# A two-layer decoder kernel: residual additions and the D*u term moved into TensorE's accumulations

## The chip, the cores and the metric

The kernel runs on one Trainium2 chip, on 8 cores that do the same work on different sequences and exchange nothing. The metric is the device time of one execution in microseconds (us), that of the slowest core.

## What is computed

The input is x, 32 sequences of 64 positions with 128 features; a core takes four sequences. Two pre-norm layers follow one another. In outline:

```
x = x + mamba(layernorm(x))
x = x + cross_attention(layernorm(x), ctx, mask)
x = x + moe(layernorm(x))                  # 8 experts, top 2, silu
x = x + causal_attention(layernorm(x))
x = x + cross_attention(layernorm(x), ctx)
x = x + moe(layernorm(x))                  # 8 experts, top 2, relu
```

The first of these is where the change has its larger part:

```
u = silu(conv(x @ in_proj)[u half] + conv_b)
delta = softplus(...); h = exp(delta * a) * h + delta * b * u;  y = sum_n h * c
y = y + u * D_param
y = y * silu(x_gate)
return y @ out_proj_w
```

All inputs and outputs are f32. layernorm subtracts the mean and divides by the root of the variance plus 1e-5, without weights.

## The kernel before

A core's 256 positions form two **streams** of 128 (t = 0 and 1); a tile of a stream is 128 positions by 128 features, or its transpose. Each stream passes through the whole decoder. The five engines are TensorE (PE), the vector engine (DVE), ScalarE (ACT), GpSimd (POOL) and SyncE (SP), which only issues the loads and stores. `program(t)` writes a stream's steps down in order; a step may have a part on several engines under one name. Each engine's queue is in order, and the table `TURNS` says for each engine how many steps of stream 0, then of stream 1, then of stream 0 again it takes in turn, so the interleaving of the streams is a list of numbers. Waits between engines are semaphores; a wait stops everything behind it on its engine.

Steps that the prediction speaks of, with the line of their instruction in the profile:

- The scan has 8 steps of 2 states each. A step s has `decay` (ACT, four exponentials, L863), `inflow` (DVE, L1113, writes PSUM), `scan` (DVE, L1124), `weigh` (POOL, L1011, for stream 1 with an addition, L1014; the last step is split between POOL, L1008, and DVE's `weigh_last`, L1101) and `add` (PE, sums the weighed states in PSUM bank 0 of the stream by products with the identity). Decays, states and weighed states lie in rings of three, so scan s waits for weigh s-3.
- Before a stream's scan DVE splits b and c into bf16 parts (L1136 to L1157) and forms `delta` (L1167) and `du` (L1171) from a softplus on ACT (L876 to L880).
- `skip` (DVE, L1146) sets y_sum to u * D_param for both streams. After the scan `sum_y` (L1192) adds the scan's PSUM sum, `gate_y` (L1198) multiplies by the gate, PE's `gate_y` makes the output projection in two products, and `mix` (L1202) adds the residual x_in and writes x_mix.
- A layer norm l is `stats` (L1085), `spread_of` (mean and variance, L1089), the root on POOL (`stats`, L988, 0.55 us), `norm` (DVE, L1093, writes xn), a transpose on PE (L522) and a copy to xT on ACT (L840). For l = 1, 3, 4 POOL's `norm` (L996) adds the next block's output bias into the residual and signals `biased`.
- `context` makes the keys and values of the second cross attention: products on PE, V_1 on DVE (L1186), the wide keys Kx on POOL (L1036).
- Both attentions of layer 1 end in `turn_out` (a transpose, L760, and ACT's copy, L921) and `out1`: one product on PE, then DVE's addition to x_res (L1296), which layer norms 4 and 5 read.
- The experts are `up` (four products, 128x128) and `down` (two or four products); DVE adds each weighted result to x_res (L1364).

`WARM` lists **fills**: products of a bf16 tile of 512 columns with itself, ahead of named PE steps, whose result nobody reads. An f32 product of 128x128 leaves two records in the trace, a fill one.

## Time and profile before

| | us |
|---|---|
| median of 3 runs | 160.22 (159.90 to 160.37) |
| the profiled execution | 160.44 |
| its span, slowest core | 158.7 |
| spans of the 8 cores | 157.4 to 158.7 |
| PE busy / DVE / ACT / POOL, share of the span | 90% / 68% / 51% / 32% |
| granted TensorE clock, all cores | 1.00 |

The profiled execution's own time holds the span of the slowest core and what lies around it, here 1.7 us. An engine's share says how long it was occupied over the whole span; which engine holds the others up changes from stage to stage. "Idle before" in a timeline row is the time in which the engine stood still ahead of that row, with the instruction that released it.

### The profile page before, as it was taken

To read this page: it belongs to the slowest core of one execution; us is meant where nothing else is said; L and a number is where in the kernel's file an instruction comes from. 1 tells how busy PE (TensorE), PEld (TensorE's weight loads), DVE (VectorE), ACT (ScalarE), POOL (GpSimd) and SP (SyncE) were. 2 spreads that over 40 slices of the span, in tenths; PEclk is the share of its full clock that TensorE was granted. 3 is DMA by queue.
4 is the path that set the end of the run, shared out by engine and by line. 5 is a ranking of instruction groups with operands and counts; after the bars stand their busy time and mean duration, and the time that the engine had idled before them with its cause. 6 is when DMAs were issued, how large, how long until landed. Compare 5 with 4: busy or idle time off the path is not lost.

```text
span 158.7 us, 3633 instructions; the slowest of 8 cores (157.4 to 158.7 us)
## 1 busy us (share of the span) xinstructions
PE 143.5 (90%) x1384; PEld 116.5 (73%) x1393; DVE 108.5 (68%) x292; ACT 81.7 (51%) x227; POOL 51.4 (32%) x75
## 2 busy tenths in 40 slices
PE   6996899987997996999999999979899899999993
PEld 2474767875673785989996799666478778798993
DVE  2279967998799997449837947566776664376452
ACT  3197699829778780265541293271345343064300
POOL 6201353850797953323832133613000200100000
PEclk9999999999999999999999999999999999999999
DMA  6699999999200000000000000000000000000001
GB/s 97 188 318 331 363 327 308 384 293 349 88 0 0 6 0 0 4 0 0 4 4 2 0 0 4 2 0 4 0 0 4 0 0 2 4 0 0 4 0 33
DMA packets 2339, 12.40 MB, mean 78 GB/s; under 512 B 393, under 2 KB 1042, under 8 KB 1810
## 3 DMA queue, kind: packets, MB, share of 16 engines
q1 hardware_dynamic: 2320, 12.17, 24.1%
q8 instruction: 11, 0.18, 0.5%
q14 instruction: 6, 0.05, 0.1%
q10 hardware_dynamic: 2, 0.00, 0.0%
HBM read 12.04 MB, written 0.13 MB: 77 GB/s over the span
## 4 chain that ended last, share of the span: by engine, by line
PE 48%; issue 23%; DVE 13%; ACT 6%; POOL 4%; DMA 4%; POOLq 0%; SPq 0%; DVEq 0%
PE ps L508 45%; DMA pack_front<-in_w_in 4%; DVE swept L1124 3%; ACT decay L863 2%; DVE ps L1113 2%; PE ps L689 2%; POOL swept L1011 2%; POOL rstd L988 1%; PE ps L522 1%; DVE xn L1093 1%; DVE scores L1278 1%; DVE row_max L1206 1%; DVE row_sum L1215 1%; ACT KT L844 1%; ACT V L848 1%
## 5 line engine op out<-in xcount | busy, mean ns | idle before, releaser
L508 PE MATMUL ps<-xT,pack_moe 128*128 128x128 f32 x256 | 34.3, 279 | 0.0
L508 PEld LDWEIGHTS ps<-xT,pack_moe 128*128 128x128 f32 x256 | 30.9, 192 | 2.5 <-issue 1.8
L863 ACT ACTIVATE decay<-late,pack_mamba 128x126 f32<-128x126 f32 x64 | 20.0, 393 | 3.5 <-DVE late L1167 3.5
L1364 DVE SCALAR_TENSOR_TENSOR x_res<-ps,gate,x_res 128x128 f32<-128x128 f32 x32 | 11.1, 348 | 14.7 <-PE ps L508 14.5
L1011 POOL TENSOR_TENSOR swept<-swept,c_copy 128x512 f32<-128x512 f32 x14 | 18.1, 1296 | 9.4 <-DVE swept L1124 9.3
L1124 DVE TENSOR_TENSOR_SCAN swept<-decay,ps 128x512 f32<-128x512 f32 x16 | 19.4, 1216 | 1.2 <-ACT decay L863 0.7
L988 POOL TENSOR_TENSOR rstd<-mean_var,half 128x1 f32<-128x1 f32 x12 | 6.6, 549 | 40.7 <-DVE mean_var L1089 40.7
L508 PE MATMUL ps<-swept,ident 128*128 128x256 f32 x54 | 14.6, 396 | 1.4 <-POOL swept L1014 1.0
L508 PE MATMUL ps<-pack_moe,swept 128*128 128x128 f32 x96 | 13.8, 280 | 0.8 <-DVE x_res L1364 0.8
L508 PE MATMUL ps<-pack_moe,pack_front 128*128 128x128 f32 x96 | 13.9, 281 | 0.4 <-DVE x_res L1364 0.4
L508 PE MATMUL ps<-warm 128*128 128x512 bf16 x34 | 11.8, 459 | 1.7 <-DVE warm L1374 1.3
L840 ACT COPY xT<-ps 128x128 f32<-128x128 f32 x12 | 3.2, 265 | 19.6 <-PE ps L522 19.5
L508 PEld LDWEIGHTS ps<-pack_moe,swept 128*128 128x128 f32 x96 | 12.0, 191 | 1.5 <-issue 1.2
L508 PEld LDWEIGHTS ps<-swept,ident 128*128 128x128 f32 x54 | 9.4, 189 | 4.9 <-POOL swept L1011 1.7
L508 PEld LDWEIGHTS ps<-pack_moe,pack_front 128*128 128x128 f32 x96 | 12.0, 191 | 1.1 <-issue 0.9
L943 ACT ACTIVATE decay<-ps 128x256 f32<-128x256 f32 x16 | 6.1, 382 | 12.7 <-PE ps L508 12.6
L1113 DVE TENSOR_TENSOR ps<-late,ps 128x512 f32<-128x512 f32 x16 | 11.0, 694 | 1.4 <-PE ps L508 0.7
L908 ACT ACTIVATE scores<-scores 128x512 f32<-128x512 f32 x12 | 7.4, 628 | 6.3 <-DVE scores L1278 4.5
L1021 POOL TENSOR_TENSOR swept<-gated,decay 128x256 f32<-128x256 f32 x8 | 5.8, 724 | 12.9 <-DVE gated L1337 12.9
L1021 POOL TENSOR_TENSOR pack_front<-gated,decay 128x256 f32<-128x256 f32 x8 | 6.2, 774 | 8.1 <-DVE gated L1337 8.0
L508 PEld LDWEIGHTS ps<-warm 128*128 128x128 bf16 x43 | 4.7, 115 | 4.7 <-issue 1.9
L949 ACT ACTIVATE swept<-ps,pack_moe 128x128 f32<-128x128 f32 x16 | 4.6, 367 | 5.7 <-PE ps L508 5.7
(161 smaller groups left out, 266.1 us busy)
## 6 DMA issues: line engine op xcount, KB each, us to landing
pack_moe<-in_moe SPq DMA_DIRECT2D x1, 4120.0 KB
pack_moe<-in_moe SPq DMA_DIRECT2D x1, 3076.0 KB, 21.8
pack_attn<-in_attn SPq DMA_DIRECT2D x1, 1088.0 KB, 12.1
pack_keys<-in_keys SPq DMA_DIRECT2D x1, 1024.0 KB, 8.5
pack_attn<-in_attn SPq DMA_DIRECT2D x1, 514.0 KB, 23.1
pack_attnx<-in_attnx SPq DMA_DIRECT2D x1, 385.0 KB, 12.7
pack_shape<-in_shape SPq DMA_DIRECT2D x1, 326.0 KB, 9.9
pack_front<-in_w_in SPq DMA_DIRECT2D x1, 260.0 KB, 5.8
```

Source lines behind the costliest of these rows:

```text
L508: return pe.matmul(out_ap, lhsT, rhs, start=start, stop=stop)
L840: act.copy(xT[:, cols(t)], at(t, norm_bank(l), P)).then_inc(xT_ready[t], 1)
L863: ins = act.activation(later(decay[:, s % RING, i, c, :]), later(delta[:, c, cols(t)]), ACT.Exp, scale=a_neg[:, c, n:n + 1])
L908: act.activation(rows_of(t, j), rows_of(t, j), ACT.Exp).then_inc(exp_done[t], 1)
L943: act.mul(upper[:, t, e % RING, :], at(t, e % RING)[:, C0 * P:2 * C0 * P], 0.5)
L949: ins = act.activation(hidden[t][:, e % RING, c, :], at(t, bank_slot(m, e) % RING)[:, c * P:(c + 1) * P], ACT.Relu, bias=b_1[:, e, c:c + 1])
L988: pool.tensor_tensor(rstd[:, t:t + 1], mean_var[:, t, 1:2], half[:, t:t + 1], ALU.pow).then_inc(rstd_ready[t], 1)
L1011: pool.tensor_tensor(weighed[:, s % RING], state[:, s % RING], c_rows, ALU.mult).then_inc(hc_done[t], 1)
L1021: pool.tensor_tensor(hidden[t][:, e % RING, 0:C0, :].rearrange("p c t -> p (c t)"), gated[:, t, e % RING, :], upper[:, t, e % RING, :], AL ...
L1113: dve.tensor_tensor(bank(inflow_bank(t, s)).rearrange("p (i c t) -> p i c t", i=PAIR, c=NC), du[:, :, cols(t)].unsqueeze(1).to_broadcast([ ...
L1124: dve.tensor_tensor_scan(state[:, s % RING].rearrange("p i c t -> p (i c t)"), decay[:, s % RING].rearrange("p i c t -> p (i c t)"), bank( ...
L1364: dve.scalar_tensor_tensor(x_res[:, t, :], at(t, 3, D), gate[:, t, e:e + 1], x_res[:, t, :], ALU.mult, ALU.add).then_inc(acc_done[t], 1)
```

## The change

Two edits of the same kind, and a new order.

1. **D*u through PE.** skip and sum_y are gone. A new step `fold` on POOL forms once, for both streams, lifted = u_act * gate_act (128x512) and w_lift = D_param * w_out (two of 128x128), since (y + D*u) * g @ W = (y*g) @ W + (u*g) @ (D*W). A new step `lift(t)` on PE opens the accumulation in bank 2 with the identity times x_in and adds two products of lifted with w_lift; `gate_y` on DVE is one multiplication that reads the scan's sum from PSUM, and PE's gate_y adds its two products onto lift's.
2. **Residuals through PE.** With lift the bank holds x_in + mamba output, and `mix` is gone. In `out1(t, k)` PE first adds the identity times x_res, after a new wait for `biased`, then the projection; DVE's addition is gone. For layer norms 1, 4 and 5 `stats` and `norm` read PSUM, and a new step `keep` copies the sum to x_mix or x_res (one DVE copy of 128x128) between `spread_of` and `norm`, while POOL makes the root.
3. **Order.** All four lists of `TURNS` and the list of fills are new. After the opening there are 26 fills in place of 31.

```diff
+SUMMED_BANK = {1: 2, 4: 0, 5: 0}
@@ def scan(t)
+        if t == 0 and s == RING:
+            steps.append(("fold", t))
@@ def layer_norm(t, l)
-    return [(name, t, l) for name in ("stats", "spread_of", "norm")]
+    return [(name, t, l) for name in ("stats", "spread_of", "keep", "norm")]
@@ def program(t)
-    steps += scan(t) + [("sum_y", t), ("gate_y", t)]
+    steps += scan(t) + [("lift", t), ("gate_y", t)]
@@ WARM (before, then after)
-    ("norm", 0, 2): 1, ("probs", 0, 0, 0): 5, ("project1", 0): 2, ("spread", 0, 1): 5, ("turn_out", 0, 2): 2,
-    ("up", 0, 1, 0): 2, ("context", 1, 0): 2, ("keys0", 1, 0): 4, ("norm", 1, 1): 2, ("up", 1, 0, 0): 2,
-    ("up", 1, 1, 0): 2, ("values1", 1, 1, 0): 1, ("values1", 1, 2, 0): 1,
+    ("norm", 0, 1): 1, ("out1", 0, 1): 1, ("probs", 0, 0, 0): 6, ("project1", 0): 2, ("scores0", 0, 0): 1,
+    ("scores1", 0, 2, 0): 1, ("spread", 0, 1): 7, ("turn_out", 0, 2): 1, ("up", 0, 1, 0): 2, ("context", 1, 0): 1,
+    ("keys0", 1, 0): 1, ("out1", 1, 1): 1, ("out1", 1, 2): 1,
@@ tensor
+            def lift(t):
+                pe.wait_ge(folded, 1 + NC)
+                pe.wait_ge(scan_done[t], STEPS)
+                mm(at(t, 2, D), ident, x_in[:, t, :], True, False)
+                for c in range(NC):
+                    mm(at(t, 2, D), lifted[:, c, cols(t)], w_lift[:, c, :], False, False)
@@ tensor, gate_y
-                    ins = mm(at(t, 2, D), y_sum[:, c, cols(t)], w_out[:, c, :], c == 0, c == NC - 1)
+                    ins = mm(at(t, 2, D), y_gated[:, c, cols(t)], w_out[:, c, :], False, c == NC - 1)
@@ tensor, out1
+                pe.wait_ge(biased[t], k + 1)
+                mm(at(t, 0, D), ident, x_res[:, t, :], True, False)
                 pe.wait_ge(o1T_ready[t], k)
-                mm(at(t, 0, D), O1T[:, cols(t)], w[("w_p1", "w_px")[k - 1]]).then_inc(attn_done[t], 1)
+                mm(at(t, 0, D), O1T[:, cols(t)], w[("w_p1", "w_px")[k - 1]], False, True).then_inc(attn_done[t], 1)
@@ gpsimd
+            def fold(t):
+                pool.wait_ge(gate_ready, 1)
+                pool.wait_ge(u_ready, STREAMS * NC)
+                pool.tensor_tensor(lifted[:], u_act[:], gate_act[:], ALU.mult).then_inc(folded, 1)
+                pool.wait_ge(loaded["mamba"], 16)
+                pool.wait_ge(loaded["shape"], 16)
+                for c in range(NC):
+                    pool.tensor_scalar(w_lift[:, c, :], w_out[:, c, :], d_par[:, c:c + 1], None, ALU.mult).then_inc(folded, 1)
@@ vector
-                return ((x_in, x_mix)[l] if l < 2 else x_res)[:, t, :]
+                if l in SUMMED_BANK:
+                    return at(t, SUMMED_BANK[l], D)
+                return (x_in if l == 0 else x_res)[:, t, :]
+            def keep(t, l):
+                if l in SUMMED_BANK:
+                    dve.tensor_copy((x_mix if l == 1 else x_res)[:, t, :], ln_input(t, l))
-            def sum_y(t):
-                dve.wait_ge(y_added[t], STEPS)
-                y = y_sum[:, :, cols(t)]
-                mark(dve.tensor_tensor(y, y, at(t, 0, NC * P).rearrange("p (c t) -> p c t", c=NC), ALU.add), "sum_y", t)
             def gate_y(t):
-                after("sum_y", t)
+                dve.wait_ge(y_added[t], STEPS)
                 dve.wait_ge(gate_ready, 1)
-                y = y_sum[:, :, cols(t)]
-                dve.tensor_tensor(y, y, gate_act[:, :, cols(t)], ALU.mult).then_inc(yg_ready[t], 1)
-            def mix(t):
-                dve.wait_ge(mamba_done[t], 1)
-                mark(dve.tensor_tensor(x_mix[:, t, :], x_in[:, t, :], at(t, 2, D), ALU.add), "mix", t)
+                dve.tensor_tensor(y_gated[:, :, cols(t)], at(t, 0, NC * P).rearrange("p (c t) -> p c t", c=NC), gate_act[:, :, cols(t)], ALU.mult).then_inc(yg_ready[t], 1)
-            def out1(t, k):
-                dve.wait_ge(attn_done[t], k + 1)
-                dve.wait_ge(biased[t], k + 1)
-                mark(dve.tensor_tensor(x_res[:, t, :], x_res[:, t, :], at(t, 0, D), ALU.add), "out1", t, k)
```

How the order moves at three places. A scan is printed as `SCALAR_TENSOR_TENSOR swept<-decay,ps`, an inflow as `TENSOR_TENSOR ps<-late,ps`; the line numbers of the changed kernel differ.

**DVE, the middle of stream 0's scan,** from the inflow of step 4 on, which stands ahead of scan step 3. Before:

```order
L1113 TENSOR_TENSOR ps<-late,ps 128x512
L1124 SCALAR_TENSOR_TENSOR swept<-decay,ps 128x512
L1113 TENSOR_TENSOR ps<-late,ps 128x512
L1186 TENSOR_TENSOR V_1<-ps,pack_attnx 64x16x8 x2
L1124 SCALAR_TENSOR_TENSOR swept<-decay,ps 128x512
L1113 TENSOR_TENSOR ps<-late,ps 128x512
L1124 SCALAR_TENSOR_TENSOR swept<-decay,ps 128x512
L1113 TENSOR_TENSOR ps<-late,ps 128x512
```

Now:

```order
L1141 TENSOR_TENSOR ps<-late,ps 128x512
L1152 SCALAR_TENSOR_TENSOR swept<-decay,ps 128x512
L1141 TENSOR_TENSOR ps<-late,ps 128x512
L1152 SCALAR_TENSOR_TENSOR swept<-decay,ps 128x512
L1208 TENSOR_TENSOR V_1<-ps,pack_attnx 64x16x8 x2
L1141 TENSOR_TENSOR ps<-late,ps 128x512
L1152 SCALAR_TENSOR_TENSOR swept<-decay,ps 128x512
L1141 TENSOR_TENSOR ps<-late,ps 128x512
```

V_1 stood before scan step 4 and stands behind it.

**DVE, the layer norm of stream 0 after its scan, among the first scan steps of stream 1.** Before:

```order
L1124 SCALAR_TENSOR_TENSOR swept<-decay,ps 128x512
L1192 TENSOR_TENSOR y_sum<-y_sum,ps 128x2x128
L1198 TENSOR_TENSOR y_sum<-y_sum,gate_act 128x2x128
L1113 TENSOR_TENSOR ps<-late,ps 128x512
L1202 TENSOR_TENSOR x_mix<-x_in,ps 128x128
L1085 BN_STATS stats<-x_mix 128x6
L1089 BN_AGGR mean_var<-stats 128x2
L1093 TENSOR_SCALAR xn<-x_mix,mean_var,rstd 128x128
L1124 SCALAR_TENSOR_TENSOR swept<-decay,ps 128x512
```

Now:

```order
L1152 SCALAR_TENSOR_TENSOR swept<-decay,ps 128x512
L1214 TENSOR_TENSOR early<-ps,gate_act 128x2x128
L1109 BN_STATS stats<-ps 128x6
L1113 BN_AGGR mean_var<-stats 128x2
L1141 TENSOR_TENSOR ps<-late,ps 128x512
L1117 COPY x_mix<-ps 128x128
L1121 TENSOR_SCALAR xn<-ps,mean_var,rstd 128x128
L1152 SCALAR_TENSOR_TENSOR swept<-decay,ps 128x512
```

The addition to y_sum and the one that writes x_mix are gone, the statistics come before the second inflow, and a copy to x_mix stands where the root is waited for. (In the changed kernel y_gated lies in the tile early.)

**PE, the end of stream 1's second attention of layer 1,** beside the experts of both streams (`xT,pack_moe` is up, `pack_moe,pack_front` and `pack_moe,swept` are down, `V_1,probsT` the attention's values, `ident,xn` transposes). Before:

```order
L689 MATMUL ps<-ident,scores 128x128 x8
L508 MATMUL ps<-warm 128x512
L508 MATMUL ps<-V_1,probsT 64x18 x16
L508 MATMUL ps<-xT,pack_moe 128x128 x4
L760 MATMUL ps<-ident,xn 128x128
L508 MATMUL ps<-pack_moe,pack_front 128x128 x4
L508 MATMUL ps<-pack_attnx,xT 128x128
L508 MATMUL ps<-xT,pack_moe 128x128 x4
L508 MATMUL ps<-pack_moe,pack_front 128x128 x4
L522 MATMUL ps<-ident,xn 128x128
L508 MATMUL ps<-warm 128x512 x2
L508 MATMUL ps<-xT,pack_moe 128x128 x4
```

Now:

```order
L700 MATMUL ps<-ident,scores 128x128 x8
L513 MATMUL ps<-xT,pack_moe 128x128 x4
L513 MATMUL ps<-V_1,probsT 64x18 x16
L513 MATMUL ps<-pack_moe,pack_front 128x128 x4
L771 MATMUL ps<-ident,xn 128x128
L513 MATMUL ps<-warm 128x512
L513 MATMUL ps<-x_res,ident 128x128
L513 MATMUL ps<-pack_attnx,xT 128x128
L513 MATMUL ps<-xT,pack_moe 128x128 x4
L513 MATMUL ps<-pack_moe,pack_front 128x128 x4
L527 MATMUL ps<-ident,xn 128x128
L513 MATMUL ps<-xT,pack_moe 128x128 x4
```

The up products moved ahead of the values and a group of down products ahead of the transpose; a fill and the identity product stand behind it, and the two fills behind the last transpose are gone.

Elsewhere: weigh_last(0) moved from behind the first bf16 part of stream 1's b and c to behind its du; on POOL fold stands between weigh 3 and weigh 4 of stream 0, Kx(0) moved from behind weigh 4 of stream 0 to behind the root of layer norm 1, and the bias addition to x_mix of stream 0 behind weigh 3 of stream 1.

## Rows read from the trace of the kernel before

**Rows 1.** The page's first line.

```profile
span 158.7 us, 3633 instructions; the slowest of 8 cores (157.4 to 158.7 us)
```

**Rows 2.** Table by stage: window and its length, busy us (instructions) per engine, clock, DMA.

```profile
16.00:34.00 18.00, 16.98 (x112) 13.02 (x114) 15.59 (x22) 14.02 (x42) 10.70 (x9) 1.00 1.05 342
34.00:62.00 28.00, 24.06 (x268) 18.19 (x268) 25.62 (x44) 19.99 (x51) 17.21 (x18) 1.00 0.23 79
62.00:138.00 76.00, 71.83 (x792) 60.97 (x798) 48.27 (x156) 32.20 (x89) 19.43 (x30) 1.00 0.01 2
138.00:157.00 19.00, 17.94 (x150) 16.83 (x149) 10.26 (x40) 6.47 (x24) 0.00 (x0) 1.00 0.01 4
```

**Rows 3.** Timeline, 24 to 28 us: start, length, engine, line, what, count, idle before.

```profile
24.55 0.70 DVE L1113 TENSOR_TENSOR ps<-late,ps 128x512 f32<-128x512 f32 x1
...
26.02 0.59 DVE L1186 TENSOR_TENSOR V<-ps,pack_attnx 64x128 f32<-64x128 f32 x2 [0.77 <-PE ps L508]
...
26.64 1.22 DVE L1124 TENSOR_TENSOR_SCAN swept<-decay,ps 128x512 f32<-128x512 f32 x1
...
27.94 1.27 POOL L1011 TENSOR_TENSOR swept<-swept,c_copy 128x512 f32<-128x512 f32 x1 [2.07 <-DVE swept L1124]
```

**Rows 4.** Timeline, 29 to 37 us, ACT and DVE.

```profile
29.19 1.27 ACT L863 ACTIVATE decay<-late,pack_mamba 128x126 f32<-128x126 f32 x4
...
32.84 0.41 DVE L1101 TENSOR_TENSOR swept<-swept,c_copy 128x256 f32<-128x256 f32 x1
...
36.36 1.22 DVE L1124 TENSOR_TENSOR_SCAN swept<-decay,ps 128x512 f32<-128x512 f32 x1 [0.15 <-ACT decay L863]
```

**Rows 5.** Timeline, 37 to 41 us, DVE and POOL.

```profile
37.50 0.40 DVE L1192 TENSOR_TENSOR y_sum<-y_sum,ps 128x256 f32<-128x256 f32 x1
...
39.23 0.29 DVE L1202 TENSOR_TENSOR x_mix<-x_in,ps 128x128 f32<-128x128 f32 x1 [0.26 <-PE ps L508]
...
40.15 0.55 POOL L988 TENSOR_TENSOR rstd<-mean_var,half 128x1 f32<-128x1 f32 x1 [6.31 <-DVE mean_var L1089]
...
41.00 1.22 DVE L1124 TENSOR_TENSOR_SCAN swept<-decay,ps 128x512 f32<-128x512 f32 x1
```

**Rows 6.** Timeline, 58 to 62 us, DVE and PE.

```profile
58.66 0.99 DVE L1101 TENSOR_TENSOR swept<-swept,c_copy 128x256 f32<-128x256 f32 x1
...
60.87 0.42 DVE L1192 TENSOR_TENSOR y_sum<-y_sum,ps 128x256 f32<-128x256 f32 x1 [0.16 <-PE ps L508]
...
62.07 0.33 PE L522 MATMUL ps<-ident,xn 128*128 128x128 f32 x1 [1.23 <-DVE xn L1093]
```

**Rows 7.** Timeline, 64 to 138 us, single places.

```profile
64.88 0.59 PE L508 MATMUL ps<-warm 128*128 128x512 bf16 x2
...
85.54 0.34 DVE L1093 TENSOR_SCALAR xn<-x_res,mean_var,rstd 128x128 f32<-128x128 f32 x1
...
100.08 0.49 PE L508 MATMUL ps<-xT,pack_attnx 128*128 128x128 f32 x2 [0.35 <-ACT xT L840]
...
132.22 1.14 PE L508 MATMUL ps<-V,probsT 128*64 128x18 f32 x32 [0.24 <-ACT probsT L912]
...
137.65 0.33 PE L522 MATMUL ps<-ident,xn 128*128 128x128 f32 x1 [0.20 <-DVE xn L1093]
```

**Rows 8.** Timeline, 147 to 149 us, PE: two groups of four products (two records each).

```profile
147.89 1.06 PE L508 MATMUL ps<-pack_moe,swept 128*128 128x128 f32 x8
...
148.79 1.06 PE L508 MATMUL ps<-xT,pack_moe 128*128 128x128 f32 x8
```

**Rows 9.** Groups by line and shape: count, busy us, mean ns, idle before.

```profile
L1346 DVE TENSOR_SCALAR swept<-ps,pack_moe 128x128 f32<-128x128 f32 x16 | 4.5, 343 | 0.0
...
L1093 DVE TENSOR_SCALAR xn<-x_res,mean_var,rstd 128x128 f32<-128x128 f32 x8 | 2.8, 345 | 2.3 <-POOL rstd L988 2.3
...
L1036 POOL TENSOR_TENSOR Kx<-kT,pack_shape 128x512 f32<-128x512 f32 x2 | 2.3, 1130 | 0.0
...
L996 POOL TENSOR_TENSOR x_res<-x_res,pack_attn 128x128 f32<-128x128 f32 x2 | 0.9, 454 | 0.9 <-DVE xn L1093 0.9
```

More of the change, by code:

```diff
@@ L830, in _ @@
             fill(bank(7), WARM_CONV)
[L831 removed]
+            run("tensor", {"keep_warm": keep_warm, "x_proj": x_proj, "turn_ctx": turn_ctx, "steps": steps_of, "spread": spread, "add": add_states, "keys0": keys0, "values_c": values_of_context, "context": context, "lift": lift, "gate_y": gate_y, "norm": norm, "queries0": queries0,
                  "scores0": scores0, "probs": probs, "values0": values0, "out0": out0, "project1": project1, "queries_x": queries_x,
@@ L1053, in _ @@
             pool.tensor_copy(turn16[:], kc[:, K_TURN:K_COS]).then_inc(ones_set, 1)
-            run("gpsimd", {"act": act_of_expert, "context": context, "stats": stats_root, "norm": norm, "weigh": weigh, "sum0": sum0})
+            run("gpsimd", {"fold": fold, "act": act_of_expert, "context": context, "stats": stats_root, "norm": norm, "weigh": weigh, "sum0": sum0})
         @block.vector
@@ L1140, in bc_rest @@
                 mark(dve.tensor_tensor(bc_res[:, cols(t)], bc_psum(t), bc_split[:, cols(t)], ALU.subtract), "bc_rest", t)
-            def skip(t):
-                if t == 0:
-                    dve.wait_ge(u_ready, 2 * NC)
-                    for k in range(NC):
-                        dve.tensor_scalar(y_sum[:, k, :], u_act[:, k, :], d_par[:, k:k + 1], None, ALU.mult)
             def bc_next(t):
```

51 lines of the change are left out of this document (25 added, 26 removed), and 20 rows, old and new, of the table TURNS.

## The prediction

> **What bounds the kernel now.** The page comes first, for the span of 158.7 us [rows 1]. Its shares are means over very different stages and decide nothing, so the table by stage comes next [rows 2]. In it TensorE is PE. From 62 us to the end PE is busy 71.8 of 76 us and 17.9 of 19: the two streams' experts and attentions fill its queue, and whatever is added there costs its own length unless it falls into a wait. From 34 to 62 us the vector engine (DVE) is busy 25.6 of 28 us and PE only 24.1, fills included. Between 16 and 34 us no engine is full in the mean (PE 17.0, DVE 15.6, ACT 14.0, POOL 10.7 of 18), so what counts there is the order in the queues. The granted clock is 1.00 in every stage, the upper level (2.4 GHz).
>
> Third is the timeline where the two scans meet, for what the in-order DVE queue stands at. At 26.02 us it had waited 0.77 us for the product that feeds V_1, and scan step 4 of stream 0, queued behind, began at 26.64 [rows 3]. The inflow ahead of it ran from 24.55 to 25.25, after scan step 3, so the step stood ready for 1.4 us. The scan of stream 1 starts at 36.36 [rows 4] and its second step at 41.00, behind the whole layer norm of stream 0: y_sum at 37.50, x_mix at 39.23, the root at 40.15 [rows 5].
>
> **The change, part by part.** All times are of the profiled execution: span 158.7, its own time 160.44 us, which lies 0.22 above the median of 160.22.
>
> *Work added to PE.* Three products per stream in lift and one identity product in each of four out1: 10 of 128x128 f32. Four such products follow four others after 0.90 us [rows 8], so each takes 0.224 us, together 2.24. The fills after the opening go from 31 to 26. Two take 0.59 us in a row against 0.38 for one [rows 7], a pitch of 0.21, so five fewer are 1.07 less. PE's work grows by 1.2 us.
>
> *The scan of stream 0, 16 to 34 us.* DVE now runs scan 4 before V_1. With scan 3 shifted little, scan 4 begins at about 25.2 instead of 26.64. The later inflows and scans (0.70 and 1.22 each) move up until decay 7 holds them: it starts at 29.19 and takes 1.27, and its ACT order stays close to what it was [rows 4]. Steps 6 and 7 then run at 29.5 and 30.7 and end at 31.9 instead of 32.7, 0.8 us earlier. POOL receives fold in the gap that it had before weigh 4, 2.07 us [rows 3]. Fold is not in the trace: its 512-wide product has the shape of L1036, 1.13, its two 128-wide ones lie near L996, 0.45 each [rows 9]. That is 2.0, and I take it, since the shapes are the same. The ends are 1.7 (the small ones at a quarter of the large) and 3.4 (as long as the large). POOL starts it near 25.5 and frees at 27.5, weigh 4 (1.27) ends at 28.8, and scan 7, the first that waits for it, starts at 30.7: covered, and even at 3.4 just so. skip, which stood before a delta that waited for ACT's logarithm, I count at nothing.
>
> *The start of stream 1.* weigh_last (0.41, [rows 4]) goes from the head of the chain bc_split, delta, du to its end: delta comes about 1.1 us earlier, the first scan 0.8 to 0.9.
>
> *The layer norm after the scan.* On DVE the 0.40 us of y_sum and the 0.29 of x_mix vanish [rows 5]. The norm reads the statistics from PSUM, and inflow(1,1) and the copy to x_mix fill the wait for the root. Walked through: scan(1,0) from 35.5 to 36.7, gate_y to 37.2, two PE products to 37.8, stats and mean to 38.3, inflow to 39.0, copy and norm to 39.65, scan(1,1) there instead of at 41.00. That is 1.3 us, of which 0.85 is the earlier start. lift (0.67) runs on PE while gate_y is on DVE, and its only cover is that; should it arrive late, it is worth 0.5. POOL's Kx(0) (1.04) now stands behind the root of this norm and before weigh(1,0), which moves from 41.57 to about 39.9: no loss, the scan is three steps ahead by its ring.
>
> I take 1.0 of these 1.3. Where POOL and DVE stream beside each other their instructions have stretched (weigh_last took 0.99 at 58.66 against 0.41 at 32.84 [rows 4, 6]), and more now lies side by side. The ends are 0.3 (nothing of the scan is gained, only part of y_sum and x_mix) and 1.7.
>
> *The end of the scan of stream 1.* The transpose at 62.07 waits 1.23 us on PE for xn, which stood on DVE behind y_sum (60.87) and gate_y [rows 6]. One of the two goes, 0.4; V_1 ahead of weigh_last gives 0.1 back: 0.3.
>
> *From 62 us on,* place by place. Two fills before the transpose of stream 1 go, and its xn is not late: 0.4 [rows 7]. The norm behind x_res at 85.54 comes before the two rotations: 0.2 [rows 7]. out1(0,1) is now preceded by a fill and the identity product, 0.44, in full on the path, and a further fill of 0.21 stands before the scores; against them goes the wait of 0.35 at 100.08, which four up products now cover, and 0.1 behind it [rows 7]: -0.2. out1(0,2): the addition is gone, but its copy takes the same 0.29 of DVE before rotate: 0.1. out1(1,1): a wait of 0.35 becomes 0.44 of work, and the norm is 0.3 earlier for a wait of about 0.1: 0. out1(1,2): probabilities, four up products, then the values; the wait of 0.24 at 132.22, a fill, the 0.20 at 137.65 [rows 7] and two fills that only padded go, the identity product comes: 0.4. Together 0.9.
>
> *Reading PSUM in the norm.* Six norms take their input from PSUM. The trace has a norm of 128 from SBUF at 345 ns and the same operation with a PSUM input on L1346 at 343 [rows 9], so I charge 0. The Trainium skill, VectorE: DVE Perf Modes, section Why PSUM operands drop a tier, says that an fp32 tensor_scalar loses its double rate with a PSUM input; from its 1227 ns for 2048 elements one would estimate some 0.07 us more for each, and with four of them on the path 0.3 us less gain. The rows show no such difference at this width.
>
> **The sum:** 1.0 + 0.3 + 0.9 = 2.2 us off 160.44 is 158.24; less the 0.22 to the median, **158.0 us**.
>
> **The rivals.** *The scan gives nothing.* ACT holds 14.0 of 18 us of that stage [rows 2] and its decays may pace stream 0, so that scan 4 in front only means a longer wait at step 5. The first term becomes 0.3 and of the places after 62 us half remains, 0.5: 0.3 + 0.3 + 0.5 = 1.1, time 159.1; with only 0.5 in all, 159.7. For it: decay 7 does bound the last two steps. Against: DVE had 1.4 us of pure queueing.
>
> *PE has no room (slower).* The place is 62 us to the end, the price the 2.24 us of products less the 1.07 of fills, +1.2 us, time 161.4. It decides if the waits of 0.2 to 1.23 us before the transposes stay (because the copies hold DVE as the additions did) and the earlier scan is eaten in the wait for the other stream. For it: 94% of PE's span is full there, and out1(0,1) shows just this. Against: at four places the new work lies in a named wait.
>
> *The clock falls.* Five fills fewer leave PE idle behind three transposes, while ACT copies. No row here is at the lower level (1.2 GHz), so its price is only bounded: 0 if it holds, and at half the rate one more us for each us of PE work while it lasts; over five groups of four products (4.5 us, [rows 8]) that gives 162.5. For it: nothing in this trace shows how few fills suffice. Against: a wait of 1.23 us passed at 1.00 [rows 2, 6]. The Trainium skill, TensorE: Matmul & The Clock Gate, Part 1, says that the gate follows how busy PE has recently been, which speaks against taking fills out; the trace shows no fall.
>
> *The reordering does more.* The whole 1.7 of the scan, 0.4 and 1.2 later: 3.3 us, time 156.9.
>
> **How the numbers follow.** The forecast with its own spread (157.2 to 158.8) 0.57, more 0.08, nothing from the scan 0.20, no room on PE 0.10, the clock 0.05. The range goes from 156.8 to 160.3: it holds the first three, and leaves out the two slower ones and a tail below. About 0.3% (0.5 us) is what a measurement of this kernel tells from no change. Below 159.74: 0.57 + 0.08 + 0.15 = 0.80. Within 0.3%: 0.05 of the third and 0.04 of the fourth, 0.09. Slower: 0.06 + 0.05 = 0.11.
>
> **What the profile will show.** Right: scan 4 of stream 0 starts before V_1, near 25.2; fold lies on POOL in 2.0 us and nobody waits for it; scan(1,1) about 1 us before 41.0; no wait over 1 us before the transpose near 61; a PE stretch from there to the end of about 95.7 us instead of 96.6; the clock 1.00. Wrong: a scan step that waits for POOL or ACT just as long as it did for V_1; a lift after yg_ready; a norm from PSUM well over 345 ns; an identity product that waits for biased.

## The result, and the profile after

The changed kernel takes 157.6 us (median of 4 runs, 157.56 to 157.7) against 160.17 for the kernel before (4 runs, 159.9 to 160.37): ratio 0.984, 95% interval 0.982 to 0.986, 2.57 us less. The forecast was 158.0 with a range from 156.8 to 160.3. The profiled execution of the changed kernel took 157.56 us; the first line of its page and the one on busy time:

```profile
span 155.8 us, 3669 instructions; the slowest of 8 cores (154.7 to 155.8 us)
...
PE 144.9 (93%) x1408; PEld 119.0 (76%) x1408; DVE 106.4 (68%) x288; ACT 81.5 (52%) x227; POOL 53.3 (34%) x78
```

The span is 2.9 us shorter than before [rows 1]. The table by stage, in the columns of [rows 2] (window and length, PE, PEld, DVE, ACT, POOL, clock, DMA):

```profile
16.00:34.00 18.00, 17.36 (x121) 13.71 (x122) 16.19 (x25) 14.34 (x44) 11.91 (x11) 1.00 1.03 346
34.00:62.00 28.00, 26.66 (x292) 20.91 (x290) 23.95 (x45) 20.09 (x54) 18.85 (x20) 1.00 0.21 74
62.00:138.00 76.00, 72.61 (x809) 62.38 (x808) 48.65 (x158) 33.00 (x95) 18.50 (x29) 1.00 0.01 2
```

From 34 to 62 us DVE is busy 23.95 us instead of 25.62, and PE 26.66 instead of 24.06: the work has changed engines, and later work has moved into the window. The shown trace of the kernel before lacks the records of 9 of its 43 fills; on core 0 of the same execution, which has all of them, PE is busy 24.26 us in this window, not 24.06, and 72.46 us from 62 to 138, not 71.83. The clock is 1.00 in every stage. The timeline from 24 to 28 us, DVE and POOL, answers to [rows 3]:

```profile
24.51 1.21 DVE L1152 TENSOR_TENSOR_SCAN swept<-decay,ps 128x512 f32<-128x512 f32 x1
25.18 1.27 POOL L1014 TENSOR_TENSOR lifted<-u_act,gate_act 128x512 f32<-128x512 f32 x1
25.64 0.56 DVE L1208 TENSOR_TENSOR V<-ps,pack_attnx 64x128 f32<-64x128 f32 x2
26.42 1.20 POOL L1018 TENSOR_SCALAR w_lift<-pack_shape,pack_mamba 128x128 f32<-128x128 f32 x2
26.68 0.70 DVE L1141 TENSOR_TENSOR ps<-late,ps 128x512 f32<-128x512 f32 x1 [0.48 <-PE ps L513]
27.59 2.50 POOL L1033 TENSOR_TENSOR swept<-swept,c_copy 128x512 f32<-128x512 f32 x2
```

Scan step 4 starts at 24.51 instead of 26.64, ahead of V_1, which no longer waits; behind V_1 the inflow of the next step now waits 0.48 us for PE. Fold fills POOL from 25.18 to 27.59, 2.41 us, and weigh 4 follows at once. The layer norm of stream 0 behind the scan, against [rows 5]:

```profile
37.43 0.30 DVE L1109 BATCH_NORM_STATS2 stats<-ps 128x6 f32<-128x128 f32 x1 [0.80 <-PE ps L513]
37.77 0.20 DVE L1113 BATCH_NORM_AGGREGATE mean_var<-stats 128x2 f32<-128x9 f32 x1
37.88 0.68 DVE L1141 TENSOR_TENSOR ps<-late,ps 128x512 f32<-128x512 f32 x1
38.04 0.57 POOL L1001 TENSOR_TENSOR rstd<-mean_var,half 128x1 f32<-128x1 f32 x1 [5.53 <-DVE mean_var L1113]
38.46 0.28 DVE L1117 COPY x_mix<-ps 128x128 f32<-128x128 f32 x1
38.58 1.04 POOL L1058 TENSOR_TENSOR Kx<-kT,pack_shape 128x512 f32<-128x512 f32 x1
38.66 0.40 DVE L1121 TENSOR_SCALAR xn<-ps,mean_var,rstd 128x128 f32<-128x128 f32 x1
38.97 1.21 DVE L1152 TENSOR_TENSOR_SCAN swept<-decay,ps 128x512 f32<-128x512 f32 x1
```

The root is 2.1 us earlier than before and the second scan of stream 1 2.03 earlier (38.97, before 41.00), of which 0.3 come from the opening (see below). Inflow (L1141) and the copy to x_mix lie beside the root. Kx on POOL lies beside the norm; that will matter. The norm is 0.40 us long, not 0.345. The end of stream 1's scan, against [rows 6]:

```profile
56.79 0.73 POOL L1030 TENSOR_TENSOR swept<-swept,c_copy 128x256 f32<-128x256 f32 x1 [0.77 <-DVE swept L1152]
56.81 0.58 DVE L1208 TENSOR_TENSOR V<-ps,pack_attnx 64x128 f32<-64x128 f32 x2
57.42 0.43 DVE L1129 TENSOR_TENSOR swept<-swept,c_copy 128x256 f32<-128x256 f32 x1
...
59.07 0.42 DVE L1214 TENSOR_TENSOR early<-ps,gate_act 128x256 f32<-128x256 f32 x1 [0.79 <-PE ps L513]
59.41 0.34 DVE L1121 TENSOR_SCALAR xn<-x_res,mean_var,rstd 128x128 f32<-128x128 f32 x1
...
59.81 0.33 PE L527 MATMUL ps<-ident,xn 128*128 128x128 f32 x1
```

weigh_last takes 0.43 us instead of 0.99, y_sum is gone, and the transpose stands at 59.81 instead of 62.07.

**One clock for all kernels.** The opening varies by some tenths of a us from execution to execution (scan step 0 of stream 0 starts at 15.79 us on core 0 of the kernel before, at 16.39 on the core whose rows are shown, and at 16.07 in the shown rows of the changed kernel, so 0.32 us of every difference between shown rows is the opening). Behind it the schedule repeats to a few hundredths on every core read for the table. So kernels are compared by distance: the start of an instruction less the start of scan step 0 of stream 0 on the same core, a core at clock 1.00. "T(t,l)" is ACT's copy of the transposed norm l of stream t, "scan(t,s)" the scan instruction on DVE. Worked out so from the timelines, in us (e1 to e4 and e8 are experiments of the next section: the new operations alone, the new orders alone, and the changed kernel with D*u, out1 or the mixer's residual undone):

| | before | changed | e1 | e2 | e3 | e4 | e8 |
|---|---|---|---|---|---|---|---|
| scan(0,4) | 10.30 | 8.44 | 10.29 | 8.44 | 8.44 | 8.45 | 8.44 |
| scan(1,0) | 20.03 | 19.03 | 20.01 | 19.03 | 19.03 | 19.04 | 19.03 |
| scan(1,1) | 24.66 | 22.91 | 23.90 | 24.38 | 23.44 | 22.93 | 23.88 |
| T(0,2) | 46.10 | 44.11 | 45.22 | 45.87 | 45.09 | 44.12 | 44.91 |
| T(1,1) | 49.29 | 46.87 | 48.89 | 48.63 | 47.85 | 46.88 | 47.67 |
| T(0,3) | 67.56 | 65.57 | 67.16 | 67.33 | 66.55 | 65.58 | 66.37 |
| T(1,2) | 69.97 | 67.78 | 69.58 | 69.54 | 68.76 | 67.79 | 68.59 |
| T(0,4) | 83.43 | 80.93 | 83.16 | 82.94 | 81.90 | 81.19 | 81.73 |
| T(0,5) | 95.90 | 93.38 | 95.46 | 95.76 | 94.35 | 94.01 | 94.18 |
| T(1,4) | 108.29 | 105.58 | 107.66 | 108.15 | 106.56 | 106.41 | 106.39 |
| T(1,5) | 121.70 | 118.98 | 121.00 | 121.82 | 119.96 | 120.06 | 119.79 |

In some executions on the chips of e1 to e8 cores of a die showed a lower clock, of the kernel before too, so distances are read on cores at 1.00, and of e6, e7 and e8 one execution without such a core is left to give a time.

The whole change is worth 121.70 - 118.98 = 2.72 us at T(1,5), the last transpose. Of these 1.75 stand at scan(1,1), 1.99 at T(0,2).

### The profile page after: what moved, and what is told of

Same layout as the page of the kernel before. It is cut to its first block, busy times and chain, and to the rows that moved or that the text cites. A ratio compares the mean times of both kernels' runs of the same rounds, so it can differ in the third digit from the quotient of the medians.

```text
span 155.8 us, 3669 instructions; the slowest of 8 cores (154.7 to 155.8 us)
## 1 busy us (share of the span) xinstructions
PE 144.9 (93%) x1408; PEld 119.0 (76%) x1408; DVE 106.4 (68%) x288; ACT 81.5 (52%) x227; POOL 53.3 (34%) x78
## 4 chain that ended last, share of the span: by engine, by line
PE 76%; DVE 13%; ACT 4%; issue 4%; POOL 2%; POOLq 0%
PE ps L513 70%; PE ps L700 3%; DVE swept L1152 2%; PE ps L527 2%; DVE ps L1141 2%; POOL swept L1033 2%; DVE scores L1290 1%; DVE row_max L1286 1%; DVE x_res L1371 1%; DVE row_sum L1227 1%; ACT decay L876 1%; DVE xn L1121 1%; DVE scores L1222 0%; DVE row_max L1218 0%; PE ps L771 0%
## 5 line engine op out<-in xcount | busy, mean ns | idle before, releaser
L513 PE MATMUL ps<-warm 128*128 128x512 bf16 x38 | 13.4, 456 | 1.2 <-DVE warm L1381 1.2
L1141 DVE TENSOR_TENSOR ps<-late,ps 128x512 f32<-128x512 f32 x16 | 11.0, 692 | 1.1 <-PE ps L513 0.5
L925 ACT COPY probsT<-ps 128x512 f32<-128x512 f32 x12 | 6.9, 589 | 2.4 <-PE ps L700 1.9
```

Of the source, the lines that this page charges most:

```text
L513: return pe.matmul(out_ap, lhsT, rhs, start=start, stop=stop)
L925: act.copy(probsT[:, t, j * HP // 2:(j + 1) * HP // 2].rearrange("p h q -> p (h q)"), at(t, probs_bank(k) + j)).then_inc(pT_ready[t], 1)
L1141: dve.tensor_tensor(bank(inflow_bank(t, s)).rearrange("p (i c t) -> p i c t", i=PAIR, c=NC), du[:, :, cols(t)].unsqueeze(1).to_broadcast([ ...
```

## The experiments

The theory after the result: new orders and new operations each have a share, and the shares add up. The rivals: one of the two does it all. Four kernels first.

**e1, the new operations alone.** The code of the changed kernel; orders and fills of the kernel before, with keep ahead of norm, lift ahead of gate_y and fold ahead of weigh 4.

> The edits (D*u through TensorE, identity products, copies, fold) with the queue orders and the fills of the kernel before. Theory (both halves count and add up): D*u gives 0.3 us ahead of scan step 0 of stream 0 (skip), 0.4 in the layer norm behind that scan and 0.4 at the end of stream 1's scan; four identity products cost TensorE 0.9 us after 62 us and win about 0.6 back in the waits for the additions; together 0.8 us off the kernel before: 159.4 us, ratio 0.995. Scan(1,1) near 40.2 instead of 41.0. Rival A (the edits do it all, the orders only follow): 157.6 to 158. Rival B (the edits alone only load TensorE, the orders do it all): 160.2 or more.

**e2, the new orders alone.** As the changed kernel, with every operation of the diff put back: no fold, lift or keep; skip ahead of bc_next, sum_y ahead of gate_y, mix ahead of stats 1, and the addition of out1 ahead of stats 4 and 5.

> The queue orders and fills of the changed kernel with the old operations: skip, sum_y, the addition to x_mix and the four additions to x_res on the vector engine, no fold, lift, identity product or copy. Theory (both halves add up): scan step 4 ahead of V_1 gives 0.8 us, five fills fewer and the norm before the rotations 0.9: 158.5 us, ratio 0.99. Rival A (the orders only pay with the edits): 160 us or more, since the additions again stand on the path in places that were chosen for none. Rival B (orders do it all): 157.6 us.

**e3, D*u back on DVE,** the rest as changed:

```
-        if t == 0 and s == RING:
-            steps.append(("fold", t))
...
-                for c in range(NC):
-                    mm(at(t, 2, D), lifted[:, c, cols(t)], w_lift[:, c, :], False, False)
...
+                mark(dve.tensor_tensor(y, y, at(t, 0, NC * P).rearrange("p (c t) -> p c t", c=NC), ALU.add), "sum_y", t)
```

> The changed kernel with D*u back on the vector engine: skip ahead of bc_next, sum_y ahead of gate_y, no fold on POOL and of lift only the identity product. Theory: skip costs 0.3 us ahead of scan step 0, sum_y 0.4 in the layer norm of stream 0 and 0.4 at the end of stream 1's scan (the transpose of T(0,2) at 60.9 instead of 59.8): 158.7 us, 1.1 above the changed kernel. Rival (the four products and the fold cost what the vector engine saves, since they are on TensorE's path): 157.6 us or less. If skip was hidden, scan(0,0) stays at 16.07; if not, it is at 16.39 again.

**e4, the residual of out1 back on DVE:**

```
-SUMMED_BANK = {1: 2, 4: 0, 5: 0}
+SUMMED_BANK = {1: 2}
...
-                mm(at(t, 0, D), ident, x_res[:, t, :], True, False)
...
+                mark(dve.tensor_tensor(x_res[:, t, :], x_res[:, t, :], at(t, 0, D), ALU.add), "out1", t, k)
```

> The changed kernel with only the residual of the four out1 undone: no identity product, the vector engine's addition to x_res in front of the statistics, no copy beside the root, norms 4 and 5 from SBUF. Theory (an addition of 0.29 us ahead of the statistics is on the path at four places, the identity product of 0.22 is in part hidden in a wait): 0.3 us above the changed kernel, 157.9. Rival A (TensorE is the bound there, each product costs its length): four products fewer are 0.9 us less, 156.7. Rival B (the additions are fully on the path and the products fully hidden): 1.2 us more, 158.8.

Measured on one chip, where the kernel before took 160.59 us:

| | us | ratio to before, interval | distance at T(1,5) to before |
|---|---|---|---|
| e1 operations alone | 159.69 | 0.994 (0.993 to 0.996) | -0.70 |
| e2 orders alone | 160.45 | 1.000 (0.999 to 1.001) | +0.12 |
| e3 D*u undone | 158.94 | 0.989 (0.987 to 0.991) | -1.74 |
| e4 out1 undone | 158.90 | 0.989 (0.987 to 0.990) | -1.64 |

e1 came out near its expected 159.4. Above the changed kernel by distance, e3 is 0.98 us (expected 1.1: the layer norm gives 0.53 and the end of stream 1's scan 0.45, but skip nothing where 0.3 was expected) and e4 1.08: the 0.3 of its theory was too low, and rival B (1.2, additions fully on the path and products hidden) is near. e2 did not: rival A held, the orders alone give nothing. So the shares do not add up: -0.70 and +0.12 are not -2.72. In the new orders, however, the operations do add: D*u is worth 119.96 - 118.98 = 0.98, out1 1.08, and e8 below gives 0.81 for the mixer's residual, together 2.87, where e2, which undoes all three, loses 2.84. With the old orders the same three are worth 0.70. By the table the whole is 2.14 us more than the sum of e1 and e2, and this arises at three places: 0.71 by scan(1,1), 0.66 more by T(1,2), and 0.77 behind T(1,2). Why the orders and the operations need each other at the last two was not tried. The first is the stretch from scan(1,0) to scan(1,1): 4.63 us before, 3.88 in the changed kernel, 5.35 in e2. The timeline of e2 there:

```profile
38.40 0.55 POOL L993 TENSOR_TENSOR rstd<-mean_var,half 128x1 f32<-128x1 f32 x1 [6.36 <-DVE mean_var L1096]
38.92 1.04 POOL L1041 TENSOR_TENSOR Kx<-kT,pack_shape 128x512 f32<-128x512 f32 x1
38.99 1.05 DVE L1104 TENSOR_SCALAR xn<-x_mix,mean_var,rstd 128x128 f32<-128x128 f32 x1
...
39.96 1.21 DVE L1135 TENSOR_TENSOR_SCAN swept<-decay,ps 128x512 f32<-128x512 f32 x1
```

The norm, 0.345 us long in the kernel before, takes 1.05 here and ends with POOL's Kx, which the new POOL order has put behind the root. It reads SBUF; in the changed kernel it reads PSUM, begins beside the same Kx and takes 0.40.

**e5 to e8, on one chip.** e5 is the changed kernel again.

> The changed kernel unaltered, beside the kernel before on the same chip as the next three runs, so that they can be read against it. All theories: ratio 0.984 within 0.002, and each step at the same distance from scan step 0 of stream 0 as in the first profile, to a few hundredths of a us.

e5 gave 157.37 us, ratio 0.982 (0.980 to 0.984), and each distance of the table within 0.02.

**e6, V_1 ahead of scan 4 again:** in the vector engine's list of counts one pair changes,

```
-        18, 1, 2, 1, 1, 1, 4, 8, 1, 2, 3,
+        18, 1, 1, 1, 2, 1, 4, 8, 1, 2, 3,
```

> The changed kernel with V_1 (the vector engine's context step 1 of stream 1) again ahead of scan step 4 of stream 0, nothing else moved. Theory (the 0.87 us that stream 0's scan gains comes from this one place): scan 4 starts at 10.3 us from scan 0 instead of 8.4, the last scans and the first of stream 1 (19.0) come 0.8 to 0.9 later, the kernel takes 0.8 us more, 158.4. Rival (decay 7 and the other moved steps hold the scan; the place of V_1 is only queueing that is absorbed): scan 4 moves but the first scan of stream 1 by under 0.3, and the time by under 0.3: 157.6 to 157.9.

Between the two: scan(0,4) at 10.02, scan(1,0) at 19.62 and T(1,5) at 119.56, 0.58 later, where 0.8 to 0.9 and under 0.3 were expected. The place of V_1 makes two thirds of the 0.87; what is left comes with the rest of the new order of that stretch (scan 3 is already 0.36 earlier in e6), which was not taken apart. (In the changed kernel scan 4 itself is 1.86 earlier than before; V_1 and the wait of 0.48 behind it, shown above, leave 0.87 at step 5.) Its time was 158.10 us.

**e7, weigh_last(0) back behind bc_high:**

> The changed kernel with weigh_last of stream 0 (0.4 us on the vector engine) back behind bc_high, ahead of the chain that gives delta and du of stream 1. Theory (what the move gave the chain it took from gate_y, so it is worth little): the first scan of stream 1 comes 0.4 later, at 19.4 from scan 0, y_added earlier, so that the layer norm behind it shrinks by 0.2 to 0.4 and scan(1,1) moves by 0 to 0.2; time 157.6 to 157.8. Rival (the move is worth its full length, as the prediction counted it): scan(1,1) 0.4 later or more, 158.0; more still (158.2) if beside POOL's weigh the step stretches to 1 us.

scan(1,0) at 19.21, scan(1,1) at 23.10, T(1,5) at 119.16: 0.18 later throughout. The move is worth 0.18, less than its own 0.4, as the theory had it, though the layer norm did not shrink. Its time was 157.81 us.

**e8, the mixer's residual alone back on DVE:** mix ahead of stats 1, the norm from x_mix, no identity product in lift.

> The changed kernel with only the mixer's residual back on the vector engine: lift without its identity product, the addition to x_mix ahead of the statistics, no copy, norm 1 from SBUF. Theory (the addition stands in an unfilled wait: what the comparison of e2 with e3 shows, 24.38 against 23.44 us at scan(1,1), is this part): scan(1,1) 0.9 us later than 22.9, the transpose of stream 0 behind stream 1's scan 0.8 later, 158.4. Rival (the prediction's price, the length of one addition): 0.3 us each, 157.9. Rival B (one product fewer and the same vector work: nothing): 157.6.

scan(1,1) at 23.88, T(0,2) 0.80 and T(1,5) 0.81 later; 158.47 us. The numbers of the theory held, but by luck, for its reason did not: an unfilled wait is not what the rows show.

```profile
37.22 0.29 DVE L1217 TENSOR_TENSOR x_mix<-x_in,ps 128x128 f32<-128x128 f32 x1 [0.80 <-PE ps L513]
...
38.68 1.04 POOL L1057 TENSOR_TENSOR Kx<-kT,pack_shape 128x512 f32<-128x512 f32 x1
38.75 1.05 DVE L1120 TENSOR_SCALAR xn<-x_mix,mean_var,rstd 128x128 f32<-128x128 f32 x1
```

The addition with its step costs 0.32, and the norm is 1.05 instead of 0.40 long: 0.32 + 0.65 = 0.97, what scan(1,1) loses.

**e9 to e11, on one chip** (before: 160.25 us). **e9: the old order from T(1,1) to T(0,3) on every engine (its lists are left out here), and without nine fills behind T(0,3):**

```
-    ("out1", 0, 1): 1,
-    ("project1", 0): 2,
-    ("scores1", 0, 2, 0): 1,
-    ("turn_out", 0, 2): 1,
-    ("up", 0, 1, 0): 2,
-    ("out1", 1, 1): 1,
-    ("out1", 1, 2): 1,
```

> The changed kernel with two things altered, which lie in stretches that can be told apart in one profile: between the transposes T(1,1) and T(0,3) all engines keep the order of the kernel before; and behind T(0,3) the nine fills of the changed kernel are left out (before scores, turn_out, out1, project1 and up). Theory: the stretch from T(1,1) to T(0,3), 18.70 us in the changed kernel and 18.27 before, is 18.3 again, because the down products no longer stand behind the probabilities; the fills mostly pad waits, those before scores1 and out1 of stream 0 are on the path, 0.3 us in all: 156.9. Rival A (the stretch is 18.7 also with the old order, since stream 1 now comes earlier and the loss is that of the slack between the streams): the first part gives nothing, 157.3. Rival B (the clock): without the fills the granted clock falls behind a transpose, a stretch takes over 1 us longer, 158.5 or more. Rival C (TensorE is full, every fill costs its pitch of 0.21): 1.9 less behind T(0,3), 155.3.

157.56 us, ratio 0.982 (0.978 to 0.986): no difference from the changed kernel that these runs can tell, and T(1,5) at 118.95. The stretch from T(1,1) to T(0,3) was 18.28 again, as the theory said, so the order of the stretch makes it longer; which of the moved steps does was not taken apart. But T(1,1) itself came 0.20 later (the old DVE order has norm(1,1) behind top2 and lead), and the 0.22 that T(0,3) kept was gone before T(0,4). The fills: after 81 us PE does less and the time stays. Both kernels' table by stage, the changed one first:

```profile
81.00:138.00 57.00, 53.80 (x552) 44.96 (x553) 36.64 (x122) 23.58 (x68) 10.68 (x18) 1.00 0.01 2
```

```profile
81.00:138.00 57.00, 52.16 (x544) 44.05 (x543) 36.72 (x122) 23.55 (x68) 10.67 (x18) 1.00 0.01 2
```

PE is busy 1.64 us less, the clock stays at 1.00 (2.4 GHz), and nothing comes earlier: rivals B and C are out, these fills fill waits. The run does not tell whether the 0.22 was lost to the missing fills or to the order.

**e10, fold's large product three times** (lift waits for the larger count; its line is left out)**:**

```
-                pool.tensor_tensor(lifted[:], u_act[:], gate_act[:], ALU.mult).then_inc(folded, 1)
+                for k in range(3):
+                    if k:
+                        pool.wait_ge(folded, k)
+                    pool.tensor_tensor(lifted[:], u_act[:], gate_act[:], ALU.mult).then_inc(folded, 1)
```

> The changed kernel with the 512-wide product of fold written three times, one waiting for the other: 4.9 to 5.1 us on POOL instead of 2.4. Theory (weigh 4 ends at 28.9 and the last scan of stream 0, the first that waits for it, begins at 30.5: a slack of 1.6 us): of 2.6 us more 0.9 to 1.1 come out at the first scan of stream 1, 0.9 to 1.1 later than 19.03 us from scan 0; 158.6. Rival A (there is no slack, the fold is on the path): 2.5 later, 160.1. Rival B (DVE and POOL slow each other while they stream side by side, so that the scans themselves stretch over 1.22): more than 1.1 and scans of 1.3 or more. Rival C (only y_added waits): scan 8 unmoved, gate_y up to 0.5 later.

160.12 us, ratio 0.999 (0.997 to 1.001). This is the time of rival A, but not by its mechanism. POOL:

```profile
24.41 3.97 POOL L1017 TENSOR_TENSOR lifted<-u_act,gate_act 128x512 f32<-128x512 f32 x3
...
29.52 3.71 POOL L1036 TENSOR_TENSOR swept<-swept,c_copy 128x512 f32<-128x512 f32 x3
33.19 0.73 POOL L1033 TENSOR_TENSOR swept<-swept,c_copy 128x256 f32<-128x256 f32 x1
```

and DVE:

```profile
30.82 1.22 DVE L1155 TENSOR_TENSOR_SCAN swept<-decay,ps 128x512 f32<-128x512 f32 x1 [1.10 <-POOL swept L1036]
31.96 0.26 DVE L1167 CAST bc_split<-ps 96x128 bf16<-96x128 f32 x1
...
32.58 0.74 DVE L1176 CAST bc_mid<-bc_res 32x128 bf16<-32x128 f32 x1
33.35 0.65 DVE L1177 CAST bc_split<-bc_res 32x128 bf16<-32x128 f32 x1
```

Fold is 5.11 us long (24.41 to 29.52), 2.70 more, and the last scan waits 1.10 for POOL: the slack was 1.6, as worked out. But the first scan of stream 1 is 2.10 later, not 1.1: the two casts take 0.74 and 0.65 instead of 0.39 and 0.22, 0.78 more, and each ends 0.08 us behind the POOL instruction beside it (33.32 behind 33.23, 34.00 behind 33.92). The last 0.2 of the 2.10 were not traced. The scans keep their 1.22. Rival B is right that something on DVE becomes longer, but it is not the scans.

**e11, the norms from the copy:**

```
+                if l in SUMMED_BANK:
+                    after("keep", t, l)
+                source = (x_mix if l == 1 else x_res)[:, t, :] if l in SUMMED_BANK else ln_input(t, l)
...
```

> The changed kernel with norms 1, 4 and 5 reading the copy in SBUF that keep has made, and waiting for it, instead of PSUM. Theory (a PSUM input makes the norm 0.06 us longer, 0.40 to 0.41 against 0.34 to 0.35 us, as six of six show; the wait for the copy costs as much, since the copy stands directly ahead): each norm 0.345 again, the time within 0.3 us of the changed kernel, 157.6. Rival A (the 0.06 is on the path at four places and the copy is done before the root): 0.25 less, 157.35. Rival B (norm from PSUM costs nothing, the copy's end is waited for): 0.4 more, 158.0.

157.96 us, ratio 0.986 (0.981 to 0.989); T(1,5) 0.40 later than in the changed kernel. That is rival B's number, but the wait for the copy is the smaller part of it. The loss arises in one place, scan(1,1), 0.65 later, of which 0.25 are won back further on:

```profile
37.70 0.28 DVE L1117 COPY x_mix<-ps 128x128 f32<-128x128 f32 x1
37.82 1.04 POOL L1058 TENSOR_TENSOR Kx<-kT,pack_shape 128x512 f32<-128x512 f32 x1
38.09 0.85 DVE L1124 TENSOR_SCALAR xn<-x_mix,mean_var,rstd 128x128 f32<-128x128 f32 x1
```

The norm starts 0.39 us behind the copy's start instead of 0.20, which is the wait for the copy, 0.19; and it takes 0.85 instead of 0.40, 0.45 more, and ends 0.08 behind Kx.

**e12, e11 with an idle POOL beside that norm.** On POOL context(1,0) (Kx), context(1,1) and weigh(1,0) go ahead of the root of stream 0's first layer norm:

> As e11 (norms 1, 4 and 5 read the copy in SBUF), with one more thing: on POOL Kx (1.04 us) and weigh(1,0) now stand ahead of the root of stream 0's first layer norm, so that nothing streams on POOL while that norm runs. In e11 that norm took 0.85 us instead of 0.35 with Kx beside it, where the norm that reads PSUM takes 0.40 beside the same Kx. Theory (a norm from SBUF waits for a POOL instruction that is under way, one from PSUM does not): the norm takes 0.35 again and scan(1,1) starts as far behind scan(1,0) as in the changed kernel, 3.9 us instead of 4.5; and Kx, which now runs beside the casts to bc_split and bc_mid of stream 1, makes one of these wait in turn (0.39 and 0.22 become up to 1.1 in all more), so that the first scan of stream 1 comes 0.3 to 0.9 later than 19.03. Rival (the norm was long because it waited for the copy, or because SBUF was busy otherwise): it stays at 0.8 or more, and the casts keep their 0.39 and 0.22.

```profile
31.79 1.04 POOL L1059 TENSOR_TENSOR Kx<-kT,pack_shape 128x512 f32<-128x512 f32 x1
31.95 0.96 DVE L1178 CAST bc_split<-bc_res 32x128 bf16<-32x128 f32 x1
...
39.09 0.34 DVE L1125 TENSOR_SCALAR xn<-x_mix,mean_var,rstd 128x128 f32<-128x128 f32 x1 [0.30 <-POOL rstd L1002]
```

The norm is 0.34 again with POOL idle, and the cast that now meets Kx takes 0.96 instead of 0.22 and ends 0.08 behind it. The long instruction has gone from the norm to the cast together with the POOL instruction beside it, as the theory said. scan(1,0) is 0.74 later (expected 0.3 to 0.9). scan(1,1) follows after 4.21 us, not 3.9: the root came late, behind weigh's second piece on POOL. 158.44 us, ratio 0.987 (0.984 to 0.991).

The Trainium skill, SBUF - State Buffer, section Who interferes with whom, says that casts and tensor_scalar in their two-port modes contend with GpSimd for a shared port pair, which the one that issues first holds for its whole instruction while the other is blocked, that an instruction with two SBUF inputs contends with a GpSimd instruction that reads SBUF, and that one with at most one SBUF input outside these modes does not contend. The traces of this case agree: 0.85 and 1.05 us against 0.34 for the norm from SBUF, 0.96 against 0.22 for the cast, and 0.40 for the norm from PSUM beside the same Kx. The same wait stands in both kernels where no experiment put it: bc_mid of stream 1 in the changed kernel,

```profile
31.78 0.73 POOL L1030 TENSOR_TENSOR swept<-swept,c_copy 128x256 f32<-128x256 f32 x1
...
32.20 0.39 DVE L1173 CAST bc_mid<-bc_res 32x128 bf16<-32x128 f32 x1
```

takes 0.39 and ends 0.08 behind POOL, where the same cast for stream 0 takes 0.22 with POOL idle; in the kernel before it takes 0.43. weigh_last of the kernel before, with two SBUF inputs, looks like the same thing, though no run took it apart: it took 0.99 from 58.66 [rows 6], where 0.42 is its length with POOL idle, it ended some 0.3 us behind POOL's piece, and on POOL stood

```profile
58.64 0.72 POOL L1008 TENSOR_TENSOR swept<-swept,c_copy 128x256 f32<-128x256 f32 x1 [0.76 <-DVE swept L1124]
```

No run was faster than the changed kernel by more than these runs can tell.

## Why the prediction was right, and where it was not

By distance 2.72 us were gained, 2.2 forecast; the medians gave 2.57. The total is nearer than its terms: the layer norm with the earlier start gave 0.75 more than forecast, and what follows T(0,2) 0.17 less.

- **Scan of stream 0.** Right in mechanism: scan 4 ahead of V_1 at 24.51 (said 25.2), steps 5 and 6 0.87 and step 7 0.83 earlier (said 0.8). scan(1,0) is 1.00 earlier (said 0.8 to 0.9). weigh_last behind the chain is worth 0.18 of it (e7).
- **skip at nothing.** Right: from ACT's copy of the second transposed input of the opening to scan step 0 it is 9.24 or 9.25 us on at least four cores each of the kernel before, the changed kernel and e3, which has skip. (On the others the opening is longer, with skip or without it.)
- **The layer norm: the step that failed.** The text took 1.0 of a walked 1.3 for the two together; scan(1,1) is 1.75 us earlier. Of the 0.75, 0.15 is the earlier start (1.00, walked as 0.85), and two are errors of the step. The walk set the instructions end to end and had 4.15 us from scan(1,0) to scan(1,1); it took 3.88, since a DVE instruction is recorded as starting up to 0.1 us before the one ahead ends (three times between the inflow at 37.88 and the scan at 38.97). And the discount of 0.3 for DVE and POOL side by side was wrong here, though its cause is real: it is not a stretching of everything, but the wait of certain instructions. The changed kernel has none of these beside POOL at this place: its norm reads PSUM. Reading SBUF it was 0.45 longer in e11 and 0.65 in e8.
- **"Kx behind the root: no loss."** Right for the changed kernel, for a reason that the text did not have. A norm from SBUF beside this Kx takes 1.05 us, 0.70 more than with POOL idle (e2, e8).
- **PSUM in the norm at 0.** Wrong by the row chosen. Norms from PSUM and from SBUF in the changed kernel (ns min, median, max):

```profile
L1121 DVE TENSOR_SCALAR xn<-ps,mean_var,rstd x6: 401/409/410, 38.7 to 134.2; 128x128 f32<-128x128 f32 x6
L1121 DVE TENSOR_SCALAR xn<-x_res,mean_var,rstd x4: 339/346/346, 59.4 to 106.1; 128x128 f32<-128x128 f32 x4
```

  0.063 us each. The prediction weighed the Trainium skill, VectorE: DVE Perf Modes, section Why PSUM operands drop a tier, with an estimate of 0.07, against L1346 [rows 9] and sided with the row. The trace agrees with the page; L1346 has another pair of operations, and why it is as short from PSUM was not tried. The loss is small, and it buys freedom from POOL.
- **Fold** 2.41 us instead of 2.0 (its small products 0.6 each, not 0.45), within 1.7 to 3.4, nobody waits; slack 1.6 (e10), enough also for the 3.4, as said.
- **End of stream 1's scan:** said 0.3; from scan(1,7) at 41.01 and 39.43 to T(0,2) it is 5.09 us before and 4.68 after, 0.41. The step held: y_sum and its start were 0.46 us, and weigh_last behind V_1 ends 2.36 us after the start of scan 7, before it 2.31, so 0.05 is given back (said 0.1). V_1 costs no more because it lies beside POOL's piece: weigh_last behind it takes 0.43 instead of 0.99. The scan of stream 1 itself gave 0.17 back (1.75 at scan(1,1), 1.58 at scan(1,7)).
- **From 62 us on:** said 0.9, measured 0.73. T(1,1) +0.43 (said 0.4), but it is lost again by T(0,3), in every kernel with the new orders there (18.70 us against 18.27 in the kernel before and e1): a place that the text had not looked at, where the downs of stream 0 now stand behind the probabilities. e9 shows that the orders there do it. T(1,2) +0.20 (said 0.2). out1(0,1) with what follows: T(0,4) +0.31, then -0.23 by the next attention output, 0.08 in sum (said -0.2); T(0,5) +0.25 (said 0.1); T(1,4) +0.19 (said 0); T(1,5) 0.01 (said 0.4): 0.56 is lost by the attention output of stream 1, where the four up products now stand ahead of the values (a place that the text counted as a gain only), and 0.57 won behind it. So 0.73 lies near 0.9 by luck: terms off by up to 0.4 cancel. The charge of "0.44, in full on the path" for a fill and an identity product was wrong: they stand in the wait for ACT's copy. At out1(0,1) in the changed kernel:

```profile
93.82 0.27 PE L771 MATMUL ps<-ident,xn 128*128 128x128 f32 x1
93.93 0.38 PE L513 MATMUL ps<-warm 128*128 128x512 bf16 x1
94.13 0.27 ACT L934 COPY xT<-ps 128x128 f32<-128x128 f32 x1 [1.49 <-PE ps L771]
94.14 0.38 PE L513 MATMUL ps<-x_res,ident 128*128 128x128 f32 x2
94.44 0.49 PE L513 MATMUL ps<-pack_attn,xT 128*128 128x128 f32 x2
```

  From the transpose to the projection it is 0.62 us; in the kernel before, with four down products in that wait, 0.63 (96.27 to 96.90):

```profile
96.27 0.27 PE L760 MATMUL ps<-ident,xn 128*128 128x128 f32 x1
...
96.90 0.48 PE L508 MATMUL ps<-pack_attn,xT 128*128 128x128 f32 x2
```

- **Rivals.** "PE has no room" is out: e4 takes four products off PE and is 1.08 slower. Its price was also too high for its place: it counted all ten products, but behind T(0,2) only the four identity products come and five fills go (14 to 9), and PE is busy 89.43 us there instead of 90.00 (core 1 of the changed kernel, core 0 of the kernel before). "The clock falls": 1.00 throughout, also with nine more fills left out (e9). "The scan gives nothing" is out: scan(1,0) is 1.00 earlier. "The reordering does more", 3.3 us, lies 0.6 above what was gained by distance and the forecast 0.5 below it, but e2 shows that the new orders alone do not do it.
- The PE stretch from T(0,2) to the end was to be 95.7 us: from the transpose at 59.81 to the end of the span it is 96.0.
